# The second half's product with gamma and sum to X move from VectorE to GpSimd

**Trace summary.** The page is one execution under the profiler, slowest core; times in us unless marked ns, Lnnn a source line. Parts: engine busy times, 40 slices in busy tenths (PEclk is TensorE's granted clock), DMA queues, the critical chain, the costliest instruction groups (busy, mean ns, idle before and its releaser), DMA issues.

```text
span 746.5 us, 20183 instructions
## 1 busy us (share of the span) xinstructions
PE 661.1 (89%) x4984; PEld 608.3 (81%) x4984; DVE 532.9 (71%) x2681; ACT 525.9 (70%) x1262; POOL 541.8 (73%) x790
## 2 busy tenths in 40 slices
PE   4899998899979999876786699999999999999991
PEld 3888887698856789765565699999999999999991
DVE  4777774256999948999988589755555555677783
ACT  2567677688867889657886477777777777777770
POOL 6999996266988755458777776777777777777761
PEclk9999998799999999989999599999999999999996
DMA  6987651457247625401971232333332222466564
GB/s 185 290 267 236 186 171 47 128 154 206 79 125 188 198 78 154 136 30 43 253 188 44 73 82 78 83 87 86 89 88 82 82 76 77 142 193 202 170 203 147
DMA packets 112653, 101.28 MB, mean 136 GB/s; under 512 B 13566, under 2 KB 95107, under 8 KB 112552
## 3 DMA queue, kind: packets, MB, share of 16 engines
q1 hardware_dynamic: 103016, 82.25, 39.8%
q0 software_dynamic: 8672, 17.08, 6.8%
q10 hardware_dynamic: 864, 0.79, 0.3%
HBM read 62.51 MB, written 38.46 MB: 135 GB/s over the span
## 4 chain that ended last, share of the span: by engine, by line
PE 56%; DVE 19%; POOL 10%; issue 6%; ACT 4%; DMA 3%; SPq 2%; POOLq 0%; DVEq 0%; ACTq 0%
PE PS L1651 25%; PE PS L1634 13%; PE PS L1534 4%; PE PS L1546 3%; POOL q L565 3%; POOL xx L578 3%; POOL rstd L583 2%; PE PS L1641 2%; DVE AJ L1246 2%; PE PS L1612 2%; DVE stc L1240 1%; PE PS L1588 1%; DMA W2b<-in_L_ffn_W 1%; DVE AJ L1259 1%; DVE yb L1024 1%
## 5 line engine op out<-in xcount | busy, mean ns | idle before, releaser
L618 POOL DMA_INDIRECT slots_dram<-rows_sb,slot_i x128 | 126.8, 991 | 39.0 <-issue 34.8
L1369 DVE TENSOR_TENSOR xb<-PS,W2b 128x384 f32<-128x384 f32 x142 | 79.0, 557 | 89.7 <-ACT W2b L852 87.1
L1634 PE MATMUL PS<-w2T,xb 128*128 (+1 forms) x852 | 119.3, 276 | 1.2 <-DVE xb L1369 1.1
L1634 PEld LDWEIGHTS PS<-w2T,xb 128*128 128x128 f32 (+1 forms) x852 | 106.7, 192 | 2.6 <-issue 2.0
L1651 PE MATMUL PS<-W2b,yb 128*128 128x128 f32 x852 | 108.0, 277 | 0.0
L1651 PE MATMUL PS<-W2b,xbeta 128*128 128x128 f32 x852 | 107.8, 277 | 0.0
L852 ACT ACTIVATE W2b<-PS 128x384 f32<-128x384 f32 x142 | 69.6, 490 | 54.2 <-PE PS L1651 53.6
L1651 PEld LDWEIGHTS PS<-W2b,yb 128*128 128x128 f32 x852 | 102.1, 194 | 0.1
L1651 PEld LDWEIGHTS PS<-W2b,xbeta 128*128 128x128 f32 x852 | 102.1, 194 | 0.0
L663 POOL DMA_INDIRECT y_dram<-b2b,scatter_i x64 | 63.0, 985 | 21.9 <-issue 11.8
L1546 PEld LDWEIGHTS PS<-W2b,gT 128*128 128x128 f32 x512 | 63.4, 196 | 10.2 <-ACT gT L781 7.5
(11 more groups left out here) (282 smaller groups left out, 1639.1 us busy)
## 6 DMA issues: line engine op xcount, KB each, us to landing
W2b<-slots_dram SPq DMA_DIRECT2D x142, 66.0 KB
AJ<-in_adj SPq DMA_DIRECT2D x32, 256.0 KB, 3.4
adjT_dram<-AT SPq DMA_DIRECT2D x32, 256.0 KB, 3.2
W1b<-in_L_ffn_W SPq DMA_DIRECT2D x64, 128.0 KB, 2.3
W2b<-in_L_ffn_W SPq DMA_DIRECT2D x64, 128.0 KB, 2.5
AT<-adjT_dram SPq DMA_DIRECT2D x32, 256.0 KB, 3.0
xx<-y_dram SPq DMA_DIRECT2D x52, 128.0 KB
X<-in_x SPq DMA_DIRECT2D x32, 128.0 KB, 3.6
```

The source lines that it names most:

```text
L618: gp.indirect_dma_start(slots_dram, bass.IndirectOffsetOnAxis(ap=slot_i[:, j, k:k + 1].bitcast(mybir.dt.uint32), axis=0), rows_sb[:, j], N ...
L1369: dve.tensor_tensor(hhT[:, v % 2], ps[3 + v % 2][:, 0:HC * P], sg[:, v % 2], ALU.mult).then_inc(e_hh, 1)
L1634: last = pe.matmul(ps[6 + v % 2][:, 0:D], hhT[0:h, v % 2, c * P:(c + 1) * P], w2T[0:h, bass.ds(e_of, 1), c].rearrange("p o d -> p (o d)"), ...
```

**Old kernel.**

- median of 3 runs: 749.49 us (747.01 to 751.32)
- the profiled execution, own time: 748.24 us
- its span: 746.5 us
- busy: TensorE: 661.1 us (89%)
- busy: VectorE: 532.9 us (71%)
- busy: ScalarE: 525.9 us (70%)
- busy: GpSimd: 541.8 us (73%)
- chain that ended last: PE 56%, DVE 19%, POOL 10%
- product with gamma, DVE, 32 of them: 415 ns each (median)
- sum to X, DVE, 32 of them: 426 ns each (median)
- sum of X and beta, POOL, same size: 732 ns each (median)

**Computes.**

```python
x = x + gnn0(layernorm(x), adj, ...)
# first mixture of experts: two experts for each batch
xf = layernorm(x)
h = gelu(einsum('nd,edf->enf', xf, W1) + b1)
y = einsum('enf,efd->end', h, W2) + b2
out = einsum('ne,end->nd', w_dense, y)
x = x + layernorm(out + xf) * gamma + beta      # the product and the sum that move
x = x + gnn1(layernorm(x), adj, ...)            # ELU, gate, degree norm
x = x + moe1(layernorm(x), ...)                 # top 2 of 8 for each token
```

**Change tried.** In the second half, GpSimd runs the product with gamma and the sum to X, behind the power and the small product of its tick; VectorE no longer does, and waits for the sum of an earlier batch before it writes the buffer again. The first half is as before.

```diff
--- before.py
+++ after.py
@@ -611,6 +611,14 @@
                     gp.tensor_tensor(q[:, v, 0], q[:, v, 0], minus_half[:, 0:T], ALU.pow).then_inc(f_pow, 1)
                     gp.wait_ge(f_pow, m + 1)
                     gp.tensor_tensor(nb[:, v], q[:, v, 0], nm[:, v], ALU.mult).then_inc(f_nb, 1)
+                k = n - L_X2
+                if within(n, L_X2, half) and half > 0:
+                    w = k % 4
+                    gp.wait_ge(f_n, k + 1)
+                    gp.tensor_tensor(yb[:, w], yb[:, w], fgam[:].unsqueeze(1).to_broadcast([P, T, D]), ALU.mult).then_inc(f_gm, 1)
+                    gp.wait_ge(f_gm, k + 1)
+                    gp.wait_ge(f_xbeta, k + 1)
+                    gp.tensor_tensor(tokens(X, k), yb[:, w], xbeta[:, w], ALU.add).then_inc(x2_rdy, 1)
 
             def dispatch(j, ks=range(K)):
                 gp.wait_ge(q_done, 1 + j // NTB)
@@ -1009,12 +1017,14 @@
 
             def ffn0(n, half):
                 m, k = n - L_SUM, n - L_X2
-                new, old = within(n, L_SUM, half), within(n, L_X2, half)
+                new, old = within(n, L_SUM, half), within(n, L_X2, half) and half == 0
                 v, w = m % 4, k % 4
                 py = ps[(1, 6)[m % 2]].rearrange("p (k t c) -> p k t c", k=K, t=T)
                 if new:
                     dve.wait_ge(f_xb, m + 1)
                     dve.wait_ge(f_y, m + 1)
+                    if half > 0:
+                        reused(dve, x2_rdy, m, 4)
                     dve.scalar_tensor_tensor(yb[:, v], py[:, 0], wk[:, m, 0:1], xb[:, v], ALU.mult, ALU.add).then_inc(f_sum, 1)
                 if old:
                     dve.wait_ge(f_n, k + 1)
```

**Outcome.** Slower: a run takes 1.4% more time than it did.

The kernel after takes 761.76 us, the median of 4 runs (756.61 to 762.49); before, with the runs made beside it, 750.19 us. The ratio is 1.0144, 95% interval 1.0097 to 1.0191: 11.6 us slower, outside the forecast range.

The account below looks back on a forecast made before the run. The prediction took VectorE to bound the kernel in ticks 38 to 53, with GpSimd nearly as full late on. Its terms, -3.4 + 1.1 + 5.7 + 0.6 = +4.0 on 749.5, gave 753.5 us, range 747 to 760.

Parts of the forecast that it names:

- VectorE is the bound in the early ticks: From tick 38 of the layer's pipeline, VectorE was taken to bound the kernel, busy 9.41 of 10 us.
- Taking two operations off it saves 3.4 us over ticks 38 to 46: Ticks VectorE fills alone: 0.25 us saved at each of two places, some 0.4 us after semaphores; about 3.4 us.
- The new wait costs 1.1 us in the early ticks: Early ticks: VectorE waits for GpSimd's second operation before the next first sum; one 3.5 us tick loses about 1.1.
- the circle of 4.6 us: A tick's path: sum to variance 2.1 us, power 0.71, small product 0.2, new pair 1.5; at least 4.6 us.
- From tick 47 GpSimd needs about 6.3 us for a tick: With scatters, GpSimd's ticks need 6.3 us against 3.4 to 4.5; three delay the last sum by roughly 5.7 us.
- GpSimd's lag behind that: After the late ticks, ScalarE waits for its normalisation factors: perhaps 0.5 to 1 us more, 0.6 in the sum.
- The way to the other side: Ticks 47 to 50: slack of ScalarE and TensorE absorbs the delay, leaving only VectorE's saving, 746.5 us.

**Why the prediction was wrong.**

It forecast 753.5 us (747 to 760), 4.0 us slower; measured were 761.76 us, 11.6 us slower than before. The direction held and the size didn't. Below, the pair is the product with gamma and the sum to X that moved, and the circle is the way from VectorE's first sum of a tick over its variance to GpSimd's power, small product and pair, and back to VectorE's first sum of the next tick.

**The main cause is that GpSimd has more to do in ticks 47 to 53 than these ticks were long**: with the pair moved in these seven ticks alone the kernel is 8.6 us slower. Each batch there needs a scatter or two, the graph layer's normalisation factors and the pair on GpSimd. From the first sum of tick 47 to that of tick 50 the kernel took 11.3 us before, with GpSimd busy for 7.8 of them, and 18.0 after, with GpSimd busy for 16.0. With the scatters moved to ticks 54 to 67, in both kernels, the change costs 5.2 us instead of 11.6, and a late tick takes 4.9 us instead of 6.6; before, these ticks had taken 3.4 to 4.5.

Point by point:

- *VectorE is the bound in the early ticks.* Right. *Taking two operations off it saves 3.4 us over ticks 38 to 46.* Right as far as it goes: with the new wait loosened by a fifth buffer, those ticks take 50.5 us instead of 50.2, and what VectorE's operations took there beyond the shortest of their kind, beside GpSimd's, is 8.5 us instead of 5.0. Take these 3.5 us of blocking off the 0.3 us and 3.2 us are left for the saving itself (worked out, not measured by itself). **The step that failed is that the sum ends there**: it has no term for what two more GpSimd operations do to VectorE while they run. A VectorE operation of 0.19 us took 0.73 beside one of them. The blocking of 3.5 us ate the saving. Two such operations in each tick, added to the unaltered kernel and waited for by nobody, cost it 5.0 us in these nine ticks, and its blocked time grew by the same 5.0 us.
- *The new wait costs 1.1 us in the early ticks, as only one of them is shorter than the circle of 4.6 us.* Mis-sized, and the parts named for the circle add up to 4.5 us. The wait costs 2.7 us (these nine ticks take 53.2 us with it, 50.5 with it loosened). The circle took 4.84 us in tick 47, and up to 5.5 early on; four early ticks waited for GpSimd, not one. Early ticks together: forecast 2.3 us faster, measured 3.5 us slower with the pair moved in these alone.
- *From tick 47 GpSimd needs about 6.3 us for a tick, and three such ticks delay the last sum by 5.7 us.* The mechanism was right, and the size near in part by luck. By the forecast's own figures, 6.3 us against 3.4 to 4.5, three ticks give 5.4 to 8.7 us of delay, and 5.7 lies at the low end. Measured were 4.8, 6.6 and 6.6 us, and 6.7 us of delay between ticks 47 and 50.
- *GpSimd's lag behind that costs 0.5 to 1 us more.* Mis-sized: with the pair in the late ticks alone the delay grows from 6.7 us at tick 50 to 8.3 at the end. With the fifth buffer tick 50 is only 0.4 us late, and still the end is 8.6 us late: VectorE is let go at its first sum, ScalarE waits for the graph layer's factors, 12.5 us against 4.8 before, and VectorE for ScalarE, 11.9 us against 2.3. In the late ticks VectorE's wait on GpSimd shows the overfull queue; it isn't its cause. One rival for this last part wasn't tested: from tick 50 to the last power TensorE's granted clock was 0.86 after and 0.93 before, and what this adds to the lag no run separates.
- *The way to the other side, that slack of ScalarE and TensorE absorbs the late delay and leaves 746.5 us,* didn't come about: the delay at tick 50, 9.7 us, was 11.6 at the end. (The saving of 3.4 us alone would have given 746.1.)

The forecast's terms against the runs, in us: early saving -3.4, measured -3.2; blocked operations none, +3.5; early wait +1.1, +2.7; late ticks +5.7 and lag +0.6, together 8.6 with the pair moved there alone. The measured terms add up to 11.6. That they meet the medians' difference so closely is chance: the early three are lengths in traces, and the last is a difference of medians, which its trace puts at 8.3.

**What to carry to other kernels.**

Moving work to an engine that looks idle on average has three prices, to be read in the stretch itself: its queue there with all that others wait for behind the new work, a new circle if the receiving engine itself waits for the giving one, and, between VectorE and GpSimd, the operations of the one that stand still while the other runs. A buffer that breaks the circle helps little when the queue is full (here the end came 3.0 us sooner, of 11.6); the wait then turns up at the next engine. An added copy of the work that nobody waits for prices the queue and the standing still together, before anything is moved: here 17.5 us, of which the early ticks, where the queue isn't full, showed 5.0 for the standing still alone.

Where a kernel's executions differ ahead of the change, as here by 5.7 us, times counted in the trace from a fixed instruction ahead of it compare kernels more sharply than the medians of four runs.

**What the runs showed of the hardware.**

VectorE and GpSimd hold each other up, and which of the two pays can turn on less than a trace resolves. The same two operations of tick 43 begin together, to 0.01 us, in the traces of two kernels that are the same up to there. In the timeline of after VectorE's takes 1.01 us and GpSimd's 0.73:

```profile
309.81 0.73 POOL L618 TENSOR_TENSOR yb<-yb,fgam 128x256 f32<-128x256 f32 x1
309.81 1.01 DVE L1145 TENSOR_TENSOR b2b<-b2b 128x256 f32<-128x256 f32 x1
```

With the change and the scatters begun at tick 54, VectorE's takes 0.43 and GpSimd's 1.01, and the next tick starts 1.0 us sooner:

```profile
314.76 1.01 POOL L618 TENSOR_TENSOR yb<-yb,fgam 128x256 f32<-128x256 f32 x1
314.76 0.43 DVE L1145 TENSOR_TENSOR b2b<-b2b 128x256 f32<-128x256 f32 x1
```

A scatter on GpSimd can hold VectorE up too. Two tiny operations on 128x2 elements, in the timeline of after:

```profile
340.92 1.13 POOL L626 DMA_INDIRECT slots_dram<-rows_sb,slot_i  x1 [0.61 <-issue]
...
341.36 0.69 DVE L1047 TENSOR_SCALAR nm<-mv 128x2 f32<-128x2 f32 x1
...
341.96 0.90 DVE L1048 TENSOR_SCALAR q<-mv 128x2 f32<-128x2 f32 x1
342.09 0.74 POOL L604 TENSOR_TENSOR xb<-xb,b2b 128x256 f32<-128x256 f32 x1
```

The first takes 0.69 us instead of 0.17 and ends with the scatter, at 342.05; the second, 0.16 us elsewhere, ends 0.03 us after GpSimd's next operation, at 342.86. Being short didn't help these two. But a scatter doesn't hold VectorE up over its whole length: in the kernel before the same small operation ran in its usual 0.17 us inside one, 0.31 us behind its start.

```profile
344.51 1.03 POOL L618 DMA_INDIRECT slots_dram<-rows_sb,slot_i  x1 [0.16 <-issue]
...
344.82 0.17 DVE L1037 TENSOR_SCALAR nm<-mv 128x2 f32<-128x2 f32 x1
```

GpSimd's power on 128x2 elements takes about as long as its sum on 128x256: 0.71 against 0.73 us. In the overfull ticks two such powers weigh as much as the pair that was moved.
